# Two-part segment maxima of graph attention: one product of 16 columns per row of edges, added on the vector engine

### Which function is being tuned?

```python
h = (x @ W).reshape(n, HEADS, OUT_C)            # 8 heads of 32
a1 = jnp.sum(h * attn_l, axis=-1)
a2 = jnp.sum(h * attn_r, axis=-1)
e = leaky_relu(a1[src] + a2[dst], 0.2)
seg_max = jax.ops.segment_max(e, dst, num_segments=n)
ex = jnp.exp(e - seg_max[dst])
denom = jax.ops.segment_sum(ex, dst, num_segments=n)
alpha = ex / denom[dst]
out = jax.ops.segment_sum(h[src] * alpha[:, :, None], dst, num_segments=n)
```

### What does the change do?

The two parts of the peaks become 16 columns of one product per row of edges, side by side in PSUM. The vector engine adds the two parts (`tops_of`), then takes the maximum over the rows. That puts the maximum in the step's second group of operations, `own` in the third, and the cast to bf16 behind one more drain.

```diff
+        tops_of = sb("tops_of", [P, G, HEADS])
...
-        psX_v = psX[:, 0:GH].rearrange("p (j h) -> p j h", j=G)
+        psX_v = psX[:, 0:2 * GH].rearrange("p (j q h) -> p j q h", j=G, q=2)
...
                         for j in range(G):
                             ones = hot[:, (u + 3) % U, j, :].bitcast(BF16).rearrange("p (n h) -> p n h", h=2)[:, :, 1]
-                            for q in range(2):
-                                pe.matmul(psX_v[:, j, :], ones, peaks[:, q, j, :], start=q == 0, stop=q == 1)
+                            pe.matmul(psX_v[:, j, :, :], ones, peaks[:, :, j, :], start=True, stop=True)
...
                     if n2:
-                        v.tensor_reduce(red[:], psX_v.rearrange("p j h -> p h j"), AX.X, ALU.max)
+                        v.tensor_reduce(tops_of[:], psX_v.rearrange("p j q h -> p j h q"), AX.X, ALU.add)
                     v.drain()
...
                     if n2:
-                        v.scalar_tensor_tensor(own[:], red[:], k.least[:, 0:1], tops[:, 0:HEADS], ALU.add, ALU.max)
+                        v.tensor_reduce(red[:], tops_of[:].rearrange("p j h -> p h j"), AX.X, ALU.max)
                         v.tensor_tensor(both[:, s2, 0, G, :], tops[:, 0:HEADS], tops[:, HEADS:], ALU.add)
                     if before:
                         fade(t - 1, u + 1, block_no(-1))
                     v.drain()
 
+                    if n2:
+                        v.scalar_tensor_tensor(own[:], red[:], k.least[:, 0:1], tops[:, 0:HEADS], ALU.add, ALU.max)
                     if n1:
                         v.scalar_tensor_tensor(bent[:], both[:, s1, :, :, :], SLOPE, both[:, s1, :, :, :], ALU.mult,
                                                ALU.max)
+                    v.drain()
+
                     if n2:
                         v.tensor_copy(pieces[:, :, 0], own[:])
                     v.drain()
```

### What does the profiler show before the change?

One profiled execution on the slowest core, in us unless ns is written; L12 is line 12 of the kernel. 1 busy time (PEld: TensorE's weight loads), 2 busy tenths in 40 slices (PEclk: granted clock), 3 DMA queues, 4 the chain that ended last, 5 costly groups with the idle time before them and its releaser, 6 DMA issues. The chain is left out here.

```text
span 7240.1 us, 107668 instructions
## 1 busy us (share of the span) xinstructions
PE 5242.3 (72%) x26764; PEld 3696.2 (51%) x26765; DVE 4227.6 (58%) x9515; ACT 1661.7 (23%) x3246; POOL 3566.9 (49%) x3705
## 2 busy tenths in 40 slices
PE   0677477777777777559938999777777777666484
PEld 0466255555555555436624444465555555555362
DVE  3321289998898888632455000577777777665433
ACT  0245233333333333324412333000000000000131
POOL 0000277777777777040242000577777777774423
PEclk9977689998888898679979999888888888887697
DMA  5100244444444444232322444333333333333243
GB/s 183 40 2 0 75 109 112 112 113 112 112 112 113 112 112 110 100 101 75 92 77 99 160 163 163 116 109 107 109 107 108 108 108 108 105 104 94 97 122 122
DMA packets 344765, 757.37 MB, mean 105 GB/s; under 512 B 88436, under 2 KB 209684, under 8 KB 331348
## 3 DMA queue, kind: packets, MB, share of 16 engines
q0 software_dynamic: 174720, 490.64, 24.1%
q1 hardware_dynamic: 162884, 259.29, 10.3%
q10 hardware_dynamic: 7056, 6.43, 0.3%
HBM read 568.85 MB, written 201.89 MB: 106 GB/s over the span
## 5 line engine op out<-in xcount | busy, mean ns | idle before, releaser
L824 POOL DMA_INDIRECT ga_ring<-h_dram,src_at x1624 | 1550.4, 955 | 1338.9 <-issue 1327.3
L824 POOL DMA_INDIRECT rg_ring<-y_dram,src_at x1624 | 1554.3, 957 | 1195.6 <-POOLq L917 701.1
L1624 PE MATMUL rg_psS<-rg_ring,rg_hot_w 128*128 x4032 | 1163.8, 453 | 422.2 <-SPq L803 333.3
L1624 PEld LDWEIGHTS rg_psS<-rg_ring,rg_hot_w 128*128 128x128 f32 x4032 | 913.7, 231 | 669.9 <-issue 504.7
L1050 PE MATMUL ga_psS<-ga_msg,ga_hot 128*128 128x280 f32 x4032 | 1209.3, 457 | 45.3 <-DVE ga_msg L1187 38.1
L1050 PEld LDWEIGHTS ga_psS<-ga_msg,ga_hot 128*128 128x128 f32 x4032 | 861.8, 222 | 315.5 <-DVE ga_msg L1187 87.3
L1737 DVE TENSOR_SCALAR rg_hot_t<-rg_psB,pair_node,place 128x1024 bf16<-128x1024 f32 x255 | 341.3, 1338 | 615.9 <-PE rg_psB L926 615.9
L1433 PE MATMUL rr_psY<-rr_wr,rr_xt 128*128 128x512 f32 x1568 | 676.2, 594 | 2.6 <-DMA rr_xt<-x_dram 2.6
L1187 DVE SCALAR_TENSOR_TENSOR ga_msg<-ga_psW,ga_ring 128x2112 f32<-128x2112 f32 x253 | 591.7, 2339 | 0.0
L1433 PEld LDWEIGHTS rr_psY<-rr_wr,rr_xt 128*128 128x128 f32 x1568 | 298.7, 191 | 378.0 <-issue 374.6
L2102 POOL DMA_INDIRECT f_back_y<-yg_dram,f_pos x196 | 189.7, 968 | 549.7 <-DMA yg_dram<-f_y 378.6
(11 more groups left out here) (324 smaller groups left out, 7327.6 us busy)
## 6 DMA issues: line engine op xcount, KB each, us to landing
y_dram<-rr_big SPq DMA_DIRECT2D x98, 1024.0 KB, 3.9
f_x<-xg_dram SPq DMA_DIRECT2D x224, 128.0 KB, 2.1
yg_dram<-f_y SPq DMA_DIRECT2D x224, 128.0 KB, 1.7
ga_ring<-h_dram,src_at POOLq DMA_INDIRECT x1624
rg_ring<-y_dram,src_at POOLq DMA_INDIRECT x1624
xg_dram<-x SPq DMA_DIRECT2D x2, 6272.0 KB, 32.8
f_w<-L_ffn_W SPq DMA_DIRECT2D x16, 512.0 KB
h_dram<-at_row SPq DMA_DIRECT2D x49, 136.0 KB
```

Of the source, the lines that this page charges most:

```text
L824: p.indirect_dma_start(ring[:, (g % R) * G + j, :], None, table, bass.IndirectOffsetOnAxis(ap=rows[:, g * G + j:g * G + j + 1], axis=0)).t ...
L1624: o = pe.matmul(psS[:, u % 2, 0:C], hot_w[:, u % 2, j, :], rows[:, j, :], start=j == 0, stop=j == G - 1)
```

### What were the times without the change?

| | before |
|---|---|
| median of 3 runs | 7245.9 us (7242.28 to 7249.11) |
| profiled execution: time / span | 7242.03 us / 7240.1 us |
| mean granted clock of TensorE | 0.869 |
| gathers of the attention loop (L824), first and last start | 842.1 us and 2891.6 us, 1,624 of them |
| 1000 to 1200 us: PE / DVE / ACT / POOL busy | 157.25 / 183.72 / 71.25 / 151.71 us |
| 2000 to 2200 us: PE / DVE / ACT / POOL busy | 158.09 / 179.47 / 66.85 / 151.55 us |

### Faster or slower?

Slower: a run takes 1.2% more time than it did.

| | before | after |
|---|---|---|
| median | 7246.68 us (7242.28 to 7251.06, 6 runs) | 7333.37 us (6 runs) |
| profiled execution: time / span | 7242.03 / 7240.1 us | 7333.8 / 7331.9 us |
| ratio, 95% interval | | 1.0118 (1.0104 to 1.0132) |
| mean granted clock of TensorE | 0.869 | 0.869 |
| first operation behind the loop (L892) starts at | 2949.89 us | 3040.28 us |

One of the six timed executions of the changed kernel took 20052.37 us, from a cause that is not known, and is left out of the ratio; the other five lie between 7330.01 and 7333.63 us.

A forecast was written before the change was run, and what follows sets the result against it. The gathers bound the attention loop, the vector engine nearly level; +0.42 us per step over 252 steps turns it vector-paced: 7,246 + 106 - 47 (waits absorbed) + 8 (waits remaining) = 7,313 us, range 7,280 to 7,340 us.

The forecast's parts named there:

- The gathers pace the stage, the vector engine has some 47 us to give, and then it sets the pace.: Attention loop: back-to-back gathers set the pace; vector engine waits absorb about 47 us over 252 steps, then it paces.
- 8 that would remain: Attention loop: some 8 us of vector-engine waits stay after the change, as blocks differ in their number of groups.
- The free step of 7.94 us: Vector engine's attention-loop step without its waits for gathered rows: (1,900 - 43.3) / 234 = 7.94 us.
- TensorE's halved products count for nothing.: TensorE, attention loop: 8 of 16 small products per step go, ending early or waiting for rows anyway; counted as nothing.
- The wider reduction costs 0.07 us.: Vector engine, per step: the reduction from PSUM reads 128 elements and not 64, about +0.07 us.
- The moved maximum costs 0.02 us, the third group 0.33 us.: Vector engine, per step: maximum in the shift sum's place, +0.02 us; third group's cast waits for own, bend, drain, +0.33 us.
- The added work might stay within the waits.: Attention loop: drains overlap, step grows under 0.15 us, time stays about 7,246 us; chance of within 0.2% was 0.08.

### Why was the prediction right, and where it was off?

The main cause, outright: the vector engine's step in the attention loop grew by 0.49 us where nothing hinders it (7.74 to 8.23 us), 252 times, 123 us. The loop had been paced by GpSimd's gathers, 203 groups at about 10.1 us, with the vector engine close behind, so that about 38 us of the growth went into waits for gathered rows that it had anyway (65.2 us before, 27.0 us after). Idle time that no other engine ends grew by 3 us. 123 - 38 + 3 = 88 us; from the first to the last start of the step's first operation the loop took 2,160.4 us and not 2,072.5 us, +88 us, and the kernel +87 us.

- **"The gathers pace the stage, the vector engine has some 47 us to give, and then it sets the pace."** Right in kind. With the scaling of the running sums left out, a step shorter by 0.3 us, the kernel took 7238.95 us against 7244.05 us, no gain that can be told from none: the gathers were a floor. In the changed kernel it was GpSimd that waited, 97.7 us for room in the ring and not 11.6 us. The reserve that was really used was 38 us; the forecast was 47 less 8 that would remain, 39 us. That this came out so well is partly luck: the 47 us were extrapolated from a stretch of 1,900 us, while the whole loop had 65.2 us, of which 27.0 remained, so both terms were low by 18 to 19 us and the errors cancelled. The free step of 7.94 us is 7.93 by its own numbers, and still has idle time in it that no other engine ends (31.7 us in the 1,900); unhindered the step took 7.74 us. No term of the sum used it.
- **"TensorE's halved products count for nothing."** Right. With the new product alone the kernel took 7242.6 us against 7243.34 us, although TensorE was busy 46.6 us less in 1,900 us.
- **"The wider reduction costs 0.07 us."** Right: 276 ns for 128 elements and 210 ns for 64.
- **"The moved maximum costs 0.02 us, the third group 0.33 us."** The mechanism was right and the size too small. The moved maximum did cost 0.02 us: the second group went from 1.08 to 1.10 us. The third group (from its first operation to the difference that follows the cast) went from 0.57 to 0.97 us, +0.40: `own` takes 0.15 us from start to start and not 0.1, and the gap behind the added drain is 0.17 us and not 0.15. The step grew by 0.49 us instead of 0.42, which is 252 x 0.07 = 18 us. That is nearly the whole difference between 7,313 us predicted and 7,333 us measured.
- **"The added work might stay within the waits."** No. The prediction tied this to a step that grows by under 0.15 us. This one grew by 0.49 us; the smallest growth that was run, 0.21 us per step, cost 18 us. A growth under 0.15 us was not run.

About half of the step's growth is the drain (0.25 us) and half the additional work (0.21 us). With `own` moved into the third group and one more drain ahead of the cast, but the single maximum and the products as before, the kernel took +27 us; with all of the change but that drain (the cast reading the maximum itself), +18 us. Alone each half had the reserve to itself; together they cost 87 us, not 45.

Why the drain is expensive shows in the timeline. It is not only its 0.17 us of empty time. Before, `own` stood in a group that was long anyway, and the 8-element cast ran in the shadow of the bend (`bent`, 144 elements): it started 0.23 us behind the bend's start, and now starts 0.47 us behind it. Two dependent reductions in place of one push `own` and the cast down a group each, and the cast, an operation of 0.18 us, gets a stage of its own.

On this the Trainium skill's page "VectorE: DVE Perf Modes", section "The DRAIN you can't avoid", says that a pipeline flush follows every vector operation and that the next starts when the pipe is empty, but that a next operation which is not held starts earlier. The trace agrees with the second part for operations with no explicit drain between them: in the changed kernel L1154 starts at 2013.93, 0.18 us behind the start of L1153, which takes 0.26 us. Between groups, where the kernel has an explicit drain, 0.17 to 0.25 us stand empty behind short operations.

That it is occupied time that counts, and not the later release of TensorE's next product, was shown by a sum of 0.53 us that nothing reads, put behind everything else in the step: +57 us with no change in the score chain. It is 30 us less than the change cost, mostly because some 23 us of the idle time between steps that no other engine ends disappeared behind it, while the changed kernel had 3 us more of it.

### What carries over to other kernels?

When two engines are nearly level, a cost per step is paid only above the reserve of the one that waits, so halves of a change that are cheap alone can be expensive together, and a saving on the engine behind buys nothing. Weigh operations taken off an engine with slack (here 8 of 16 small products, 46.6 us of busy time worth nothing) against what they need on the engine without. On the vector engine count the dependent groups of operations, not only the operations: one more link in a chain of small reductions costs a gap and whatever used to run in the shadow of another operation.

### What did the runs show of the hardware beyond that?

A vector operation of 128x448 that takes 0.61 us, a sum of two f32 operands in SBUF put at the end of the loop's step, held up GpSimd's indirect gathers. Of the 1,624 gathers of the loop, 182 took over 1.12 us, up to 1.69 us, and not 0.95 us; in the kernel before the longest takes 1.11 us. Together that is 101.6 us (0.40 us for each of the 253 sums), and the kernel took 106 us more. Each of the 182 ended 0.82 to 0.85 us behind the end of a sum, whether the sum was already running when the gather started or began up to 0.25 us later. A sum that began over 0.3 us behind the gather's start left it at 0.95 us. With one operand in PSUM (112 columns, read four times) a sum of the same size and length (606 against 608 ns) left the gathers at 957 ns on the mean and 1.11 us at most. None of the kernel's own operations held a gather in this way: with them alone the mean is 955 ns.

The Trainium skill's page "SBUF — State Buffer", section "SBUF: two separate sides", describes an exclusive lock on a port pair that the vector engine and GpSimd share, held for the whole instruction by an operation in a two-port mode, or by one with two SBUF inputs if the GpSimd operation reads SBUF. The traces agree that the operand's place decides (1,652.0 us of gathers with both in SBUF, 1,554.3 us with one in PSUM), and that a held gather goes on when the sum has ended.
